# Graph attention layer: a hand-fetched tile in every super, split 80 to 48 between SyncE and ScalarE

## The diff under test

The supers with q = 0 get a hand-fetched tile too (from super 4 on, 12 supers). SyncE issues 28 + 28 + 24 = 80 rows of each such tile instead of 32 + 28 + 28 = 88, ScalarE 8 + 8 + 8 + 24 = 48 instead of 8 + 8 + 8 + 16 = 40.

```diff
-HAND_QS = (1, 2, 3)
+HAND_QS = (0, 1, 2, 3)
 HANDED = [b for b in range(HAND_FIRST, SUPERS) if b % RING in HAND_QS]
 HAND_SLOT = GPS - 1
-SP_PARTS, ACT_PARTS = (32, 28, 28), (8, 8, 8, 16)
+SP_PARTS, ACT_PARTS = (28, 28, 24), (8, 8, 8, 24)
 EDGES_AT = 1
 SP_ROWS, ACT_ROWS = sum(SP_PARTS), sum(ACT_PARTS)
```

## What the kernel has to compute

```python
h = relu(layernorm(x)) @ W_node.T                      # 12500 x 128
e = edge_attr @ W_edge.T                               # 212500 x 128
att = sum(concat(h[src], h[dst], e) * a, per head)     # 212500 x 4
att = where(att > 0, att, 0.2 * att)
m = maximum(segment_max(att, dst), 0)
ex = exp(att - m[dst])
denom = segment_sum(ex, dst) + (n_edges - deg) * exp(-m)
out = x + segment_sum(ex / denom[dst] * h[src], dst)
```

## Where the time went without the edit

| | |
|---|---|
| time, median of 3 | 3078.36 us (3061.56 to 3082.94) |
| profiled execution: time, span | 3070.1 us, 3068.2 us |
| mean granted TensorE clock | 0.598 |
| busy: PE, PEld, DVE, ACT, POOL | 48%, 40%, 51%, 25%, 50% |
| chain that ended last, by engine | SyncE's queue 50%, issue 36%, unknown queue 5%, DVE 4%, ACT 2%, PE 2% |
| chain, by line | SyncE L342 (the row DMAs) 40%, SyncE L95 (load of registers) 6% |
| row DMAs issued | SyncE 3256, ScalarE 1480, 0.5 KB each |
| indirect gathers on GpSimd | 1576, mean 944 ns |

### One profiled run, no edit

How to read it: one execution, slowest core, us unless ns; L and a number is a source line. 1 busy time by engine, 2 the same in 40 slices (tenths; PEclk the granted TensorE clock), 3 DMA queues, 4 the chain that set the end, 5 groups by cost and what they waited for, 6 DMA issues and landing times.

```text
span 3068.2 us, 46638 instructions
## 1 busy us (share of the span) xinstructions
PE 1479.9 (48%) x8371; PEld 1241.7 (40%) x8372; DVE 1575.7 (51%) x4481; ACT 779.1 (25%) x2308; POOL 1535.0 (50%) x1635
## 2 busy tenths in 40 slices
PE   2523545454454354364454463553544545544555
PEld 2422435344344343253353353443433434433444
DVE  2545555454454454454553553644545555545557
ACT  1542222132122122122221221221322222222223
POOL 6324555454554555455455554554654555545520
PEclk6755656655555556555556565565565666566567
DMA  4533322222222222222222222222222223222221
GB/s 143 177 111 98 86 66 69 75 70 61 77 69 59 77 68 62 76 68 62 73 71 60 79 69 59 80 69 70 73 62 77 69 63 78 70 60 79 68 64 36
DMA packets 131419, 230.42 MB, mean 75 GB/s; under 512 B 45555, under 2 KB 90247, under 8 KB 124487
## 3 DMA queue, kind: packets, MB, share of 16 engines
q0 software_dynamic: 51968, 109.76, 15.9%
q1 hardware_dynamic: 44219, 87.75, 8.8%
q10 hardware_dynamic: 34932, 30.38, 3.1%
HBM read 182.03 MB, written 45.71 MB: 74 GB/s over the span
## 4 chain that ended last, share of the span: by engine, by line
SPq 50%; issue 36%; another core or an unknown queue 5%; DVE 4%; ACT 2%; PE 2%; ACTq 1%; DMA 1%; DVEq 0%
SPq L342 40%; SPq L95 6%; DVE bank_rn L874 1%; DMA flag_mem<-resets 1%; SPq L473 1%; SPq L486 1%; SPq L411 1%; SPq L406 1%; SPq L491 0%; ACT gath L1155 0%; PE bank_p L1484 0%; DVE zz L632 0%; DVE vals L994 0%; SPq L335 0%
## 5 line engine op out<-in xcount | busy, mean ns | idle before, releaser
L591 POOL DMA_INDIRECT gath<-h_table,idx x1576 | 1487.9, 944 | 1401.2 <-issue 451.0
L1484 PEld LDWEIGHTS bank_p<-vals,onehot 128*128 128x128 f32 x1664 | 380.6, 329 | 120.6 <-issue 105.8
L1272 ACT ACTIVATE ab<-ab_log 128x8 f32<-128x8 f32 x209 | 43.6, 208 | 1516.7 <-DVE ab_log L921 859.1
L1484 PE MATMUL bank_p<-vals,onehot 128*128 128x137 f32 x1664 | 411.2, 438 | 25.7 <-issue 25.1
L1460 PE MATMUL bank_s<-s_live,onehot_bits 128*128 128x24 bf16 x1672 | 87.3, 181 | 675.5 <-ACT onehot_bits L1300 407.3
L874 DVE TENSOR_TENSOR_SCAN bank_rn<-flag_mem,bank_rn 16x1024 f32<-16x1024 bf16 x52 | 118.7, 2283 | 524.0 <-DMA flag_mem<-resets 481.4
L1460 PEld LDWEIGHTS bank_s<-s_live,onehot_bits 128*128 128x128 bf16 x1672 | 77.4, 108 | 701.8 <-ACT onehot_bits L1300 416.5
L1484 PE MATMUL bank_w<-vals,onehot 128*128 128x137 f32 x1664 | 329.4, 373 | 23.6 <-issue 13.4
L1484 PEld LDWEIGHTS bank_w<-vals,onehot 128*128 128x128 f32 x1664 | 302.6, 269 | 92.1 <-issue 65.7
L1427 PEld LDWEIGHTS bank_rn<-w_edge_bd,ef 128*128 128x128 f32 x1664 | 314.5, 293 | 50.1 <-issue 43.4
L1427 PE MATMUL bank_rn<-w_edge_bd,ef 128*128 128x8 f32 x1664 | 311.5, 328 | 48.0 <-DMA ef<-in_edges 29.0
(11 more groups left out here) (188 smaller groups left out, 1643.7 us busy)
## 6 DMA issues: line engine op xcount, KB each, us to landing
ef<-in_edges SPq DMA_DIRECT2D x51, 1024.0 KB
gath<-h_table SPq DMA_DIRECT2D x3256, 0.5 KB
out_x<-x_all ACTq DMA_DIRECT2D x210, 128.0 KB
gath<-h_table,idx POOLq DMA_INDIRECT x1576
gath<-h_table ACTq DMA_DIRECT2D x1480, 0.5 KB
x_all<-in_x SPq DMA_DIRECT2D x14, 448.0 KB
out_x<-x_all SPq DMA_DIRECT2D x14, 448.0 KB
h_table<-gath SPq DMA_DIRECT2D x11, 462.0 KB
```

The lines of the kernel that those rows point to most:

```text
L591: e.indirect_dma_start(gath[:, q * GPS + g, t * ROW:(t + 1) * ROW], None, table, bass.IndirectOffsetOnAxis(idx[:, q, g * TILES + t:g * TIL ...
L1484: ins = e.matmul(half_p[q], onehot[q][:, t, :], vals[q][:, t, :], start=(t == 0), stop=(t == TILES - 1))
```

## A guess before measuring

The prediction took SyncE's DMA issue queue to bound the kernel. A turn of four supers grows by 18 us, over twelve turns 220 us more than before, which gives 3300 us, with a range of 3150 to 3430 us.

## Measured

The kernel now needs 4.8% more time.

| | before | after |
|---|---|---|
| time, median of 10 | 3072.78 us (3061.56 to 3086.07) | 3225.21 us (3198.29 to 3230.59) |
| profiled span | 3068.2 us | 3225.5 us |
| row DMAs, SyncE and ScalarE | 3256 and 1480 | 3920 and 2352 |
| gathers on GpSimd | 1576 | 1564 |
| mean granted TensorE clock | 0.598 | 0.597 |

The ratio is 1.0478, 95% interval 1.0447 to 1.051: slower by 4.8%, 147 us by this ratio.

What follows compares the result with a forecast made beforehand.

Steps and rivals of the forecast that it cites:

- SyncE's own queue bounds the kernel: SyncE issues 88 DMAs per hand-fetched tile; flag loads queue behind them, and VectorE waits 481.4 us in 32 of 52 supers.
- 264 rows per turn become 320; 8 off in three supers, 80 more in the fourth: SyncE's row DMAs per turn of four supers: 264 before, 320 after, by a new split and a fourth hand-fetched tile.
- The pause of a super without rows is SyncE's only slack: SyncE waits for a free ring place once per turn, in the super without rows: 13 cases, 91.7 us in all.
- The size, 18 us per turn of 4 supers and twelve turns, 220 us in all: Added time from SyncE's rows: 18 us per turn, near the middle of 9 to 32 us, 220 us over the run.
- the growth of a turn: A turn of four supers was to grow by 9 to 32 us, from 219 us to between 228 and 251 us.
- the turn before: Time of four supers before the change: 219 us, from 54.8 us per super (2794.6 us over 51).
- The reason given with them: For taking 18 us: more rows on ScalarE slow SyncE's issue, but the load becomes even.
- The price of a row, 0.62 to 0.69 us: SyncE's time to issue one row DMA: 0.62 us, or 0.69 us as the mean of three supers, one slow.
- The other side: If slow rows come only from SyncE's burst after its empty super: 0.56 us per row, about 2970 us; faster had chance 0.10.
- The strongest rival: ScalarE's added rows, above all in the walk's fourth step, hold back VectorE's factors; no chance of its own was given.

## Afterwards

### Why the prediction was right, and where its size was off

The kernel became slower by 4.8% (3072.78 to 3225.21 us), because SyncE's issue queue was already nearly full and the change gave it 664 more row DMAs (3920, not 3256). Ratios in what follows are to the kernel before, measured beside each variant. With SyncE's 80 rows in each of the 12 new supers replaced by one DMA of as many bytes, all the rest of the change in place, the kernel took 0.9614 of the time before instead of 1.0478: the rows' issue on SyncE accounts for the whole loss and more.

- "SyncE's own queue bounds the kernel": right. After the change SyncE waits for a ring place 8.7 us in all (91.7 us before), and the chain of work that ended last runs through its queue for 55% of the span (50% before). Loading the resets ahead of 24 rows cut VectorE's wait for them from 701.5 to 46 us without a gain (1.053 against 1.0478): TensorE's wait for the edge features, which the same queue loads, rose from 8.0 to 638.0 us instead. This speaks for the sum of the queue's work, and against the place of the flags in it; a run with both loads ahead of the rows was not made. The prediction told of both together, the full queue and the resets behind it; only the first is shown to be a cause.
- "264 rows per turn become 320; 8 off in three supers, 80 more in the fourth": right, and both parts could be priced. The split 80 to 48 alone made the kernel 3.1% faster, the fourth tile alone with 88 rows on SyncE 10.1% slower. Together they gave 4.8%. The diff held a gain and a larger loss.
- "The pause of a super without rows is SyncE's only slack": right in kind. In the two variants that keep or restore it (split alone, added rows in one DMA) the waits for a ring place are 100.1 and 100.2 us; in all kernels with four tiles of rows it is under 9 us.
- The size, 18 us per turn of 4 supers and twelve turns, 220 us in all: too large, 147 us measured (by the ratio; the two profiled spans differ by 157 us). The term that was mis-sized is the growth of a turn, and in it the turn before. The turn after was worked out from SyncE's rows in the steady part, 228 to 251 us, and is 237.3 us there. The turn before was taken as 219 us, the mean from the first to the last scan, which takes in quicker turns (the first two of the run take 207 and 219 us); in the steady part it is 223.9 us. Counted in one way for both, a turn grew by 13.4 us (steady part) or 12.3 us (first to last scan, 219.2 to 231.5 us), and twelve such turns are 161 or 148 us.
- That 219 + 18 = 237 us meets the measured turn is in part luck: the 18 us were set near the middle of 9 to 32 us and not worked out. The reason given with them, that more rows on ScalarE slow SyncE's issue, no run shows: with 576 of them gone the kernel took 1.0531 of the time before, not less than 1.0478.
- What made up the growth, from the traces between 600 and 2900 us: SyncE's rows took 61.4 us per super before (88 rows, 0.70 us each) and 50.5 us after (80 rows, 0.63 us each), so 184 us per turn became 202 us, 18 us more. All else in a turn of SyncE, its other loads and its pause, went from some 40 to 36 us, which gave 4 us of it back.
- The price of a row, 0.62 to 0.69 us, was right as a mean (0.63 us after), but it is a mean of two paces. At the margin the kernel's time changed by less: 0.33 us for each of the 296 rows that the split alone removed, 0.42 us for each of the 392 rows between the splits 80 and 88 with four tiles. The slow pace belongs to the time in which GpSimd gathers: with a quarter of the gathers left out 52 rows took 27.63 us instead of 38.37 us and the kernel fell 11.8% below the changed one. Added rows mostly lengthen the time in which GpSimd is quiet: between 600 and 2900 us, the row issues with no gather near them rose from 949 with 80 rows per super to 1126 with 88, while the others fell from 1898 to 1807.
- The other side, that an even load would let each row take 0.56 us and give 2970 us: it did not come. The even load did end the slow supers (88 rows in 73.4 us before) and made the mean row cheaper, 0.63 us instead of 0.70 us, but not 0.56 us. The steady super takes 59.3 us, not 52.5 us.
- The strongest rival, that ScalarE's 24 rows ahead of its factors delay the walk, had a line of the profile for it (VectorE's wait for the factors rose from 254.8 to 376.9 us). It falls: with ScalarE's 576 added row issues in the new supers replaced by 12 DMAs of 48 rows each the time did not drop (1.0531), and the kernel with the added SyncE rows in one DMA is fast though that wait is 487.6 us there.

The Trainium skill, "DMA: Bandwidth & Descriptors", section "Issuing engines are not separate DMA queues", says that DMAs begun on several engines at once save only the sequencer's time for beginning them, "which is usually small relative to the DMA itself". This case agrees with the first half: 8 rows moved to ScalarE in three supers of four saved 0.33 us of kernel time each. How long such a DMA itself takes was not measured here, so the comparison with it is open; but small or not, the time to begin it, 0.335 us per row of 528 bytes at best, adds up to what bounds this kernel. The Trainium skill, "Perfetto Trace Analysis", section "DMA Instruction — HWDGE (DVE, Sync)", tells that the profiled time of such an issue includes a wait for a descriptor generator that the sequencers of two issuing engines share. Here, taking 576 issues off ScalarE did not make this kernel faster, so no such sharing between SyncE and ScalarE shows in its time.

What stays open is the way in which GpSimd's gathers slow SyncE's issue: the making of the gathers or their traffic. It was not tried apart.

### What to carry to other kernels

An engine that only issues DMAs has no busy share on the page, yet it can be the limit: look for one that hardly waits in the steady part (here SyncE waited 50.1 us of the 1800 us from 1000 to 2800 us before, and not at all after) while others wait for what it loads. In such a queue every issue has a price, and work moved to it from an engine with slack (one gather of 0.94 us on GpSimd against 80 row issues of 0.33 us or more) is lost time; work moved from it to a neighbour with slack is won, 3.1% for 8 rows in three supers of four. When the load that others wait for is moved ahead in a full queue, look for the wait at the next load: here 701.5 us for the flags became 638.0 us for the edge features, and nothing was won. When a sum rests on a period, take it from the steady part at equal phases, not from the first to the last event.

### What the runs showed of the hardware

- SyncE issues a 528-byte row DMA each 0.335 us (28 in 9.38 us) while GpSimd is quiet or has only just begun, and each 0.74 us (52 in 38.37 us, with one load of offsets among them) under its gathers; with a fourth of the gathers gone the latter was 0.53 us. Over 2300 us of the changed kernel the mean is 0.33 us with no gather near and 0.65 us with one.
- Leaving out 8 gathers of 0.94 us per super, some 10 us with their gaps, on an engine that itself waited 577.6 us for a free place, gave the kernel 8 us per super. GpSimd was off the path, and its gathers still had most of their price. It showed in SyncE's queue, where 52 rows took 26.9 us instead of 37.0 us on the mean.
- One DMA of 80 rows in place of 80 DMAs and three loads of offsets (some 1.8 us each), with as many bytes, was worth 8.2% of the time in 12 supers: some 266 us, 22 us per super.
